# Exponents of an edge batch written also to PSUM, and the merge issued later, in a graph attention layer

**Profiler page.** The page is one execution under the profiler, slowest core; times in us unless marked ns, Lnnn a source line. Parts: engine busy times, 40 slices in busy tenths (PEclk is TensorE's granted clock), DMA queues, the critical chain, the costliest instruction groups (busy, mean ns, idle before and its releaser), DMA issues. The chain is left out here.

```text
span 1883.6 us, 26209 instructions
## 1 busy us (share of the span) xinstructions
PE 1184.7 (63%) x6559; PEld 785.4 (42%) x6559; DVE 1025.2 (54%) x1813; ACT 405.6 (22%) x964; POOL 830.9 (44%) x806
## 2 busy tenths in 40 slices
PE   7816455665666756747647666657657756657666
PEld 6703233443444444434434444334435434334454
DVE  6627545466456546546546556536646646536632
ACT  2101112212212212212212221212212221221231
POOL 0065544464364463363463463454464645445200
PEclk9957678797788878878877888877878878868897
DMA  6875654564465565474464474564464645455300
GB/s 218 272 243 164 179 155 145 155 195 145 133 188 151 153 189 151 124 214 135 130 206 136 130 212 137 147 189 140 131 202 140 186 147 163 143 166 151 109 28 18
DMA packets 167651, 297.49 MB, mean 158 GB/s; under 512 B 37207, under 2 KB 110261, under 8 KB 167606
## 3 DMA queue, kind: packets, MB, share of 16 engines
q0 software_dynamic: 62720, 205.57, 37.0%
q1 hardware_dynamic: 104886, 91.41, 16.3%
HBM read 261.73 MB, written 35.13 MB: 158 GB/s over the span
## 5 line engine op out<-in xcount | busy, mean ns | idle before, releaser
L292 POOL DMA_INDIRECT kv<-kv_rows,src_sb x784 | 827.4, 1055 | 924.5 <-DMA src_sb<-edge_src 500.9
L353 PE MATMUL bank<-hT,w_sb 128*128 128x256 f32 x800 | 262.6, 485 | 360.7 <-issue 208.0
L1130 DVE TENSOR_TENSOR prod<-kv,quad 128x1024 f32<-128x1024 f32 x196 | 238.5, 1217 | 445.1 <-remote 342.5
L353 PEld LDWEIGHTS bank<-hT,w_sb 128*128 128x128 f32 x800 | 181.7, 238 | 432.0 <-issue 249.5
L902 ACT ACTIVATE staged<-bank 128x392 f32<-128x392 f32 (+2 forms) x200 | 98.0, 490 | 1034.4 <-issue 836.7
L1149 DVE TENSOR_TENSOR ev<-kv,ev 128x1024 f32<-128x1024 f32 x196 | 239.0, 1219 | 0.2 <-ACT ev L908 0.2
L1137 DVE TENSOR_REDUCE score<-prod 128x32 f32<-128x1024 f32 x196 | 237.4, 1211 | 0.1
L373 PE MATMUL bank<-w_sb,hid 128*128 128x256 f32 x800 | 196.7, 397 | 0.0
L373 PEld LDWEIGHTS bank<-w_sb,hid 128*128 128x128 f32 x800 | 152.2, 197 | 38.5 <-issue 19.1
L722 PE MATMUL quad<-qwin,staged 32*128 32x256 f32 x1568 | 147.1, 446 | 29.4 <-issue 22.4
L318 PE MATMUL bank<-bias_hi,one_row 1*128 1x512 f32 x50 | 30.4, 607 | 209.3 <-ACT wvT L315 190.2
(11 more groups left out here) (93 smaller groups left out, 1106.9 us busy)
## 6 DMA issues: line engine op xcount, KB each, us to landing
qwin<-q_rows SPq DMA_DIRECT2D x784, 32.0 KB
kv_rows<-kv_out SPq DMA_DIRECT2D x25, 512.0 KB, 3.4
kv<-kv_rows,src_sb POOLq DMA_INDIRECT x784
agg_rows<-acc_sb SPq DMA_DIRECT2D x98, 82.5 KB
xT_sb<-xT SPq DMA_DIRECT2D x25, 256.0 KB, 3.9
agg_in<-agg_rows SPq DMA_DIRECT2D x24, 264.0 KB
xq_sb<-xT SPq DMA_DIRECT2D x24, 256.0 KB
q_rows<-q_next SPq DMA_DIRECT2D x24, 256.0 KB
```

Of the source, the lines that this page charges most:

```text
L292: return nc.gpsimd.indirect_dma_start(out=rows, out_offset=None, in_=kv_dram, in_offset=bass.IndirectOffsetOnAxis(ap=index, axis=0))
L353: last = nc.tensor.matmul(bank7[:, j * SB:(j + 1) * SB], w1_sb[:, k * HIDDEN + f * P:k * HIDDEN + (f + 1) * P], hT[:, k], start=(k == 0), ...
L1130: nc.vector.tensor_tensor(prod[:, slot % 2].rearrange("p (i c) -> p i c", c=C), kv[:, slot, :, 0:C], quad[:, :, 0:C], ALU.mult).then_inc(s ...
```

**Old kernel.**

- time, median of 3 runs: 1899.73 us (1868.58 to 1907.3)
- time of the profiled execution, its span: 1885.45 us, 1883.6 us
- TensorE matmul busy: 1184.7 us (63%)
- VectorE busy: 1025.2 us (54%)
- ScalarE busy: 405.6 us (22%)
- GpSimd busy: 830.9 us (44%)
- mean granted TensorE clock: 0.811 of full speed
- mean DMA rate: 158 GB/s

**Computes.**

```python
q = (feat @ Wq.T + bq).reshape(n, H, HD)
k = (feat @ Wk.T + bk).reshape(n, H, HD)
v = (feat @ Wv.T + bv).reshape(n, H, HD)
score = jnp.einsum('ehd,ehd->eh', q[edge_dst], k[edge_src])
score = jnp.clip(score / math.sqrt(HD), -10.0, 10.0)
...                       # softmax over the edges of each destination: alpha
wv = segment_sum(alpha[:, :, None] * v[edge_src], edge_dst, n).reshape(n, C)
x = feat + wv @ Wp.T + bp
h = layernorm(x, ln_g, ln_b)
h = gelu(h @ W1.T + b1) @ W2.T + b2
...
x = layernorm(feat + (x + h))
```

**Patch.** The exponent of a batch is written twice by ScalarE: to `ev` as before, and to PSUM bank 5, columns 264 to 327, in two slots. A row 0..31 is copied once to the same bank. VectorE's `weight` and `onehots` take one operand from there and no longer from SBUF. Since bank 5 also holds the merged sums, the order of its users is fixed by new waits: `weight` of batch n waits for the exponent of batch n+1, and (odd batches) for the copy of the pair before; `merge` of batch n waits until batch n+1 is weighted and is issued after `q_rows`; `exponent` of batch n waits for the merge of batch n-3. The one-hots are issued before the weighting, and the copies and stores of a pair's sums come one batch later. The load of node sums moves from the second to the third batch of a turn.

```diff
--- before.py
+++ after.py
@@ -28,6 +28,8 @@
 ST_SLOTS = 4
 EARLY_Q = 4
 STAGED = P + ACC
+EX_COL = ACC
+IOTA_COL = EX_COL + 2 * TILES * H
 GENERAL_STEPS = 15 + FC + 2 * NORM_STEPS
 
 
@@ -179,6 +181,7 @@
         s_src = [sem(f"src_in{t}") for t in range(2)]
         s_qwin = [sem(f"q_window_in{t}") for t in range(4)]
         s_kv = [sem(f"kv_in{t}") for t in range(SLOTS)]
+        s_iota = sem("iota_in_psum")
         s_oh = sem("onehots_ready")
         s_ohT = sem("onehots_transposed")
         s_stc = sem("bank_staged")
@@ -532,7 +535,7 @@
                         load_q_unit(turn)
                     elif i == 0:
                         sp.wait_ge(f_qst, 16 * (Q_UNITS - EARLY_Q))
-                    if i % 2 == 0 and exists((n - 4) // 2 if isinstance(n, int) else n, PAIRS):
+                    if i % 2 == 1 and exists(4 * turn + i // 2 - 2, PAIRS):
                         store_sums(4 * turn + i // 2 - 2, (i // 2 + 2) % 4)
                     if exists(n + 3, BATCHES):
                         load_q_windows(n + 3, (i + 3) % SLOTS, 4 * turn + (i + 3) // 2)
@@ -547,7 +550,7 @@
                         store_q_unit(turn)
                     if i == 0 and exists(turn - 4, SUPERBLOCKS):
                         store_nodes(turn - 4)
-                    if i == 1 and exists(turn - 1, SUPERBLOCKS):
+                    if i == 2 and exists(turn - 1, SUPERBLOCKS):
                         load_node_sums(turn - 1)
                     if i == 3 and exists(turn - 1, SUPERBLOCKS):
                         load_node_x(turn - 1)
@@ -702,6 +705,8 @@
 
             def merge(n, slot, p):
                 half = slot % 2
+                if exists(n + 1, BATCHES):
+                    pe.wait_ge(s_ev, n + 2)
                 if half == 0 and exists(p - 1, PAIRS):
                     pe.wait_ge(s_accc, p)
                 carried = half == 1 and exists(p - 1, PAIRS)
@@ -784,10 +789,10 @@
                         pe.wait_ge(s_stc, min(n + 2, BATCHES + 4) if isinstance(n, int) else n + 2)
                     if exists(n + 2, BATCHES):
                         transposes(n + 2 if isinstance(n, int) else (pair + 2,), (i + 2) % SLOTS)
+                    if exists(n + 1, BATCHES):
+                        q_rows(n + 1, (i + 1) % SLOTS, 2 * turn + (i + 1) // 4 + 1)
                     if exists(n - 3, BATCHES):
                         merge(n - 3, (i - 3) % SLOTS, 4 * turn + (i - 3) // 2)
-                    if exists(n + 1, BATCHES):
-                        q_rows(n + 1, (i + 1) % SLOTS, 2 * turn + (i + 1) // 4 + 1)
                     if exists(n - 2, BATCHES):
                         sums(n - 2, (i - 2) % SLOTS)
                     node_steps(turn, i)
@@ -903,8 +908,12 @@
 
             def exponent(n, slot):
                 act.wait_ge(s_clip, n + 1)
+                if exists(n - 3, BATCHES):
+                    act.wait_ge(s_mrg, n - 2)
                 if exists(n - 4, BATCHES):
                     act.wait_ge(s_part, n - 3)
+                first = EX_COL + slot % 2 * TILES * H
+                nc.scalar.activation(bank5[:, first:first + TILES * H], clipped[:, slot % 2], ACT.Exp, scale=SCALE)
                 nc.scalar.activation(ev[:, slot % 4, :, C:ACC],
                                      clipped[:, slot % 2].rearrange("p (i h) -> p i h", h=H),
                                      ACT.Exp, scale=SCALE).then_inc(s_exp, 1)
@@ -956,7 +965,7 @@
                     n = SLOTS * turn + i
                     if exists(n - 1, BATCHES):
                         exponent(n - 1, (i - 1) % SLOTS)
-                    if i % 2 == 0:
+                    if i % 2 == 1:
                         p = 4 * turn + i // 2 - 2
                         if exists(p, PAIRS):
                             copy_sums(p, (i // 2 + 2) % 4)
@@ -966,6 +975,10 @@
                         stage(n, i)
                     node_steps(turn, i)
 
+            act.wait_ge(s_qb, EARLY_Q)
+            act.wait_ge(s_const, 9)
+            nc.scalar.activation(bank5[:, IOTA_COL:IOTA_COL + WIN], iota_row[:, 0:WIN], ACT.Copy)\
+                .then_inc(s_iota, 1)
             stage(-2, 0)
             stage(-1, 1)
             turns(act, edges)
@@ -1116,10 +1129,13 @@
             def onehots(p, slot):
                 if exists(p - 4, PAIRS):
                     dve.wait_ge(s_part, 2 * p - 6)
+                if exists(p - 3, PAIRS):
+                    dve.wait_ge(s_exp, 2 * p - 4)
                 nc.vector.tensor_tensor(onehot[:, slot],
                                         dloc[:, bass.ds(p * PAIR_TILES, PAIR_TILES)].unsqueeze(2)
                                         .broadcast_to([P, PAIR_TILES, WIN]),
-                                        iota_row[:, 0:WIN].unsqueeze(1).broadcast_to([P, PAIR_TILES, WIN]),
+                                        bank5[:, IOTA_COL:IOTA_COL + WIN].unsqueeze(1)
+                                        .broadcast_to([P, PAIR_TILES, WIN]),
                                         ALU.is_equal).then_inc(s_oh, 1)
 
             def products(n, slot, turn):
@@ -1144,11 +1160,15 @@
                 nc.vector.tensor_scalar(clipped[:, slot % 2], score[:, slot % 2], CLIP / SCALE, -CLIP / SCALE,
                                         ALU.min, ALU.max).then_inc(s_clip, 1)
 
-            def weight(n, slot):
-                dve.wait_ge(s_exp, n + 1)
+            def weight(n, slot, p):
+                dve.wait_ge(s_exp, n + 2 if exists(n + 1, BATCHES) else n + 1)
+                if slot % 2 == 1 and exists(p - 1, PAIRS):
+                    dve.wait_ge(s_accc, p)
+                first = EX_COL + slot % 2 * TILES * H
                 nc.vector.tensor_tensor(ev[:, slot % 4, :, 0:C].rearrange("p i (h d) -> p i h d", d=HD),
                                         kv[:, slot, :, C:2 * C].rearrange("p i (h d) -> p i h d", d=HD),
-                                        ev[:, slot % 4, :, C:ACC].unsqueeze(3).broadcast_to([P, TILES, H, HD]),
+                                        bank5[:, first:first + TILES * H].rearrange("p (i h) -> p i h", h=H)
+                                        .unsqueeze(3).broadcast_to([P, TILES, H, HD]),
                                         ALU.mult).then_inc(s_ev, 1)
 
             def q_bias(turn):
@@ -1245,18 +1265,19 @@
                     n = SLOTS * turn + i
                     if exists(n, BATCHES):
                         products(n, i, turn)
+                    if i % 2 == 0 and exists(4 * turn + i // 2 + 2, PAIRS):
+                        onehots(4 * turn + i // 2 + 2, (i // 2 + 2) % 4)
                     if exists(n - 2, BATCHES):
-                        weight(n - 2, (i - 2) % SLOTS)
+                        weight(n - 2, (i - 2) % SLOTS, 4 * turn + (i - 2) // 2)
                     if exists(n, BATCHES):
                         scores(n, i)
-                    if i % 2 == 0 and exists(4 * turn + i // 2 + 2, PAIRS):
-                        onehots(4 * turn + i // 2 + 2, (i // 2 + 2) % 4)
                     if exists(n, BATCHES):
                         clip(n, i)
                     node_steps(turn, i)
 
             nc.vector.memset(carry_sel[:], 0.0)
             dve.wait_ge(s_dloc, 2)
+            dve.wait_ge(s_iota, 1)
             onehots(0, 0)
             onehots(1, 1)
             set_flag()
```

**After the run.** The kernel now needs 16.0% more time.

The changed kernel takes 2178.91 us (median of 10 runs, 2171.76 to 2183.2) against 1882.72 us of the kernel before in the same runs: a ratio of 1.160 (95% interval 1.156 to 1.164), slower. Ratios here are of executions in the faster of two states into which a kernel's executions fall, so they can differ a little from the quotient of two medians. The profiled execution has a span of 2179.5 us.

A forecast was written before the change was run, and what follows sets the result against it. The prediction took the length of GpSimd's gather bursts to lie on the path. 1900 - 82 saved on gathers + 36 for the new order gave about 1854 us, likeliest 1855, range 1790 to 1925.

The forecast's parts named there:

- the length of a burst lies on the path: In the edge loop, VectorE waits 16.19 us for a product started 2.9 us after a burst's last gather, so burst length counts.
- The lock of GpSimd by the weighting: In edge-loop bursts, a gather beside a weighting with both operands in SBUF takes 1.99 us, an undisturbed one 0.95 us.
- The saving of 82 us: In the edge loop's gathers, 784 x 0.105 us of excess goes, 82 us, some 3.4 us in each of 24 turns.
- The cost of the new order, 24 to 48 us: Weighting waits for the next batch's exponent, showing most behind the GELU: 1 to 2 us a turn, 24 to 48 us.
- The way to the slower side: One-batch ring costs 0.7 us per batch plus 3 us per GELU: 1957 us with two thirds showing; slower-by-over-2% chance 0.2.

**Why the prediction was wrong.**

**Main cause.** The forecast was about 1855 us; the kernel took 2178.91. While undisturbed gathers are in flight, TensorE's semaphore updates come late (are held), the worst of them until the burst has landed, and every engine that waits for TensorE stands meanwhile. By taking the weighting's second operand out of SBUF the change lets the gathers run undisturbed. In the changed kernel 202 of the 694 TensorE updates seen in the middle of the run were recorded over 5 us after their instructions' ends, up to 16.2 us, against 67 of 693 before; 175 of the 202 came after the burst's last gather packet. With only the weighting's operand moved to PSUM (to columns with other numbers than the exponents, and with one wait added), and the old order kept, the kernel took 1.162 of the time before; the whole change took 1.160. With the whole change kept and nothing altered but a pause after every four gathers, it took 0.947 of the time before, 1733.53 us, and 11 updates over 5 us late were left. TensorE's clock doesn't carry the loss: its mean granted share fell from 0.811 to 0.784, but TensorE's busy time rose by only 79 us (1184.7 to 1263.8), and by 25 us (to 1209.6) where the weighting's operand alone was moved.

**The step that failed** was that the length of a burst lies on the path, so that faster gathers end the engines' wait sooner. It was read from one row: VectorE's product started 2.9 us after the last gather was issued, behind 16.19 us idle put down to "remote". The timing was right and its meaning wrong. That product did not wait for its gather; it waited for the query rows on TensorE, whose matmuls had ended at 835.19 while their update came at 849.36. What mattered was not how long the burst is but how much is computed during it. With the pauses a burst took 30.4 us instead of 20.0, and the kernel was faster. In the kernel before, bursts that weightings had broken up held updates less: of 38, the 18 in which gathers lost over 2 us had a longest hold of 6.0 us in the mean and the next burst 28.8 us later, the other 20 had 10.0 and 40.1 us. The two kinds mostly alternate, so the node work beside them differs too, and this comparison alone doesn't show the cause. The change made bursts 1.9 us shorter (21.84 to 19.96) and the time from burst to burst 6.5 us longer (34.87 to 41.35).

**The lock of GpSimd by the weighting: right, as a local effect.** The gathers' mean fell from 1055 to 947 ns, 85 us in all, where 82 were estimated. The Trainium skill's page "SBUF — State Buffer", section "Who interferes with whom", says that a VectorE instruction with two SBUF inputs contends with a GpSimd instruction that reads SBUF, and one with at most one SBUF input, outside the 2-port perf modes, does not; the trace agrees, with 1.99 us for a gather beside a weighting before and 0.94 us beside one now.

**The saving of 82 us: right in size, where the holds are gone.** Between two kernels that pause after every four gathers, one with both operands in SBUF and one with the weighting's operand in PSUM, the difference is 74 us (1765.38 and 1691.55); the one-hots read SBUF in both. There the length of a burst does lie on the path: it fell from 31.74 to 30.18 us and the time from burst to burst from 32.04 to 30.51, and 1.53 us in each of 49 bursts is 75 us. Without the pauses the same edit cost 0.162 of the time before.

**The cost of the new order, 24 to 48 us: wrong as the kernel runs.** With the new order alone and the gathers disturbed nearly as before (1026 ns), the time was 1998.68 us, 1.081 of the time before, some 150 us more. With pauses the order adds about 0.011, some 20 us, not clear of its intervals and close to the forecast. So most of its price comes with the holds: the ring that the new waits tie (weighting, merge, sums, staging, exponent, next weighting) passes TensorE twice per batch and stands still at each held update. That link is argued from these ratios; no run varied the order against a fixed hold.

**The way to the slower side** that was named, the ring's price in every batch with 1957 us, is not what happened: the full loss appears without the ring. The 150 us that the order cost alone do lie within the 139 to 209 us that this way put on it; but on top of the moved operand, which lost 0.162 alone, the order added nothing (1.160).

**What stays open** is why a gather in flight holds TensorE's updates and not those of VectorE or ScalarE. The Trainium skill's page "SBUF — State Buffer" says in the section "Who interferes with whom" that DMA never contends with a compute engine and that TensorE and ScalarE never wait on anyone. That section is about access to SBUF, and no run here shows whether such access is what holds the updates; what the runs show is that TensorE's updates come late while gathers are in flight. The end of a matmul in a trace is modelled, so these runs can't tell a late update from a late end. But five updates came within 0.26 us for work that had taken 8.5 us, which speaks for updates that queue up.

**What to carry to other kernels.**

Before a stream of gathers is made faster, look at what the other engines do while it runs: when several engines start together just behind the end of a burst, with waits put down to "remote" or "issue", compare each semaphore's recorded update with the end of the instruction that makes it. If updates come late, break the stream up, here by waiting for the landing of four gathers before issuing the next four, and measure an edit that removes a disturbance together with such pauses. Here an engine that was slowed by another had been pacing a third.

**What the runs showed of the hardware.**

- TensorE's semaphore updates were recorded up to 14.2 us late in the kernel before and 16.2 us in the changed one, only while indirect gathers were in flight; VectorE's and ScalarE's were at most 0.03 us late. In the stage with 218 to 285 GB/s of plain transfers TensorE's were at most 0.015 us late.
- Two lines that make GpSimd wait for four gathers to land before it issues the next four lengthened a burst of the changed kernel from 20.0 to 30.4 us and took that kernel from 1.160 to 0.947 of the time before (2178.91 and 1733.53 us); in the kernel before, the same lines took it to 0.976 of its time.
